# Attention score products that contract over all 128 rows of the array, the rows beyond the head filled with zeros

## The chip, the cores and the metric

The kernel runs on one core of a Trainium2 chip. The metric is the device time of one execution in microseconds; the median of three runs is compared. The profile is of one more execution of the same program.

## The reference

The program is a chain of four blocks on 4 sequences of 1024 tokens with 128 features each (a Mamba block, a mixture of 8 experts, a second block of multi-query attention and Mamba, and six layers of local attention), each followed by a layer norm. The change lies in the multi-query attention alone. It has 16 heads of 8 features and one key and one value head:

```python
def _mqa(x, wqkv, bqkv, w_attn_out, b_attn_out):      # DIM = 128, HEADS = 16, HD = 8
    b, l, d = x.shape
    qkv = x @ wqkv + bqkv
    q = qkv[..., :DIM].reshape(b, l, HEADS, HD)
    k = qkv[..., DIM:DIM + HD]
    v = qkv[..., DIM + HD:]
    scores = jnp.einsum('blhd,bmd->bhlm', q, k) / np.sqrt(HD).astype(np.float32)
    causal = jnp.tril(jnp.ones((l, l), bool))
    scores = jnp.where(causal, scores, jnp.finfo(scores.dtype).min)
    attn = jax.nn.softmax(scores, axis=-1)
    out = jnp.einsum('bhlm,bmd->blhd', attn, v).reshape(b, l, DIM)
    return out @ w_attn_out + b_attn_out
```

## The kernel before

The blocks run one after the other, each in its own part of the program, with all engines meeting between them: the first Mamba block, the experts, the attention (function `mqa`), the second Mamba block, the local layers. All activations stay in on-chip memory.

**How a score is formed.** Queries and keys are 32-bit floats. Each is split into three bf16 parts, and a score is the sum of 8 products of parts. The 8 groups (`GROUPS`) of 8 features lie under one another in the partitions: `q_all` holds in rows 0 to 63 (`KROWS` = 64) the parts of the queries in the order `Q_PART`, `keys` those of the keys in the order `K_PART`. One matmul over these rows gives the whole score. Rows 64 to 66 (`QROWS` = 67) of `q_all` hold the three bf16 parts of the row's maximum, and the same rows of `keys` hold -1, so that a product over 67 rows gives score minus maximum.

**Two passes.** The row pass (`row`) puts scores with queries on the partitions into `s_bank` (2 buffers), and VectorE takes the maximum of each (`reduce_row`, L1447). TensorE turns the maxima (`turn`), VectorE splits them into parts (`split_max`), and the sync queue loads them into rows 64 to 66 (`load_max`). The column pass (`col`) forms scores minus maxima with keys on the partitions in `t_bank` (3 buffers), ScalarE takes the exponentials (L1372), and `product` multiplies them with the values into `o_bank`. On the diagonal a matmul of `ident16` with a mask is added (L1233, L1237, L1265). `vals`, the weights of `product`, has 32 columns a tile, of which 9 are used and the others are zero.

**Order.** The unit of work is a quad `G`: 4 heads of one sequence, 16 quads in all (4 a sequence). The column pass of a quad has 12 steps (`COL_PIECES`), and the row pass of the next quad is dealt out among them (`ROW_SHARE`), its last 4 steps already serving the quad after the next. After a sequence the sums are inverted and the output projected (`epilogue`, L1292, L1299). The order of every engine is written out by hand, with semaphores.

**Set-up.** While TensorE projects queries, keys and values (L1206, L1211, L1313), GpSimd writes the -1 rows, the masks and `spread`, and later splits a part of the queries. The parts go through DRAM: `store_q`, `store_keys`, then `load_keys` (8 DMAs a half) and `load_quad`, all on the sync queue.

Of the kernel before, what the change touches and what calls it, by code (L numbers as in the profile page):

```python
# [17 lines left out]
P = 128  # L18
# [967 lines left out]
def mqa(nc, sem, X, X1, d, consts):  # L986

    ident = consts[0]
    with ExitStack() as mem:
# [17 lines left out]
        zeros = sb("zeros", [P, QUAD, P])  # L1007
# [4 lines left out]
        kf = sb("k", [P, 2, CH])  # L1012
        kp = sb("k_parts", [P, 2, 3, CH], BF16)
        keys = sb("keys", [QROWS, TOKENS], BF16)
        vals = sb("values", [P, NT, 2, 32])
        q_all = sb("q_all", [QROWS, 2, HEADS, SEQ], BF16)
# [8 lines left out]
        att_n = sb("attended_normed", [P, 2, CH])  # L1025
        qf = X1
# [52 lines left out]
        def _(sp):  # L1079
# [18 lines left out]
            def load_keys(half):  # L1098
                sp.wait_ge(k_stored[half], 16 * 4)
                at = slice(half * 4 * CH, (half + 1) * 4 * CH)  # L1100
                for g in range(GROUPS):
                    sp.dma_start(keys[g * HD:g * HD + HD, at], k_dram[K_PART[g], :, at]).then_inc(k_landed[half], 16)
# [7 lines left out]
            def load_max(G):  # L1110
                sp.wait_ge(max_step, 5 * G + 5)
                h = G % QUADS * QUAD
                for k in range(3):
                    sp.dma_start(q_all[KROWS + k:KROWS + k + 1, G // QUADS % 2, h:h + QUAD, :], m_part[:, k, :]).then_inc(max_landed, 16)
# [36 lines left out]
        def _(pool):  # L1151
            pool.memset(keys[KROWS:QROWS, :], -1.0).then_inc(zeroed, 1)
            pool.wait_ge(zeroed, 1)
            pool.memset(zeros[:, :, :], 0.0).then_inc(mask_step, 1)
            pool.memset(spread[:, :, :], 0.0).then_inc(mask_step, 1)
            pool.wait_ge(mask_step, 2)
            pool.affine_select(out=mask_row[:, :, :], in_=zeros[:, :, :], pattern=[[0, QUAD], [-1, P]], compare_op=ALU.is_ge, fill=MASKED,
# [6 lines left out]

            pool.wait_ge(k_kept, 4)
# [36 lines left out]
        def _(pe):  # L1202
# [11 lines left out]
            def row(G, k):  # L1214
# [3 lines left out]
                if n == 0:  # L1218
                    pe.wait_ge(q_kept, 2 * FIRST + CHUNKS - FIRST)
                    pe.wait_ge(mask_step, 7)  # L1220
                if k == 0:
                    pe.wait_ge(q_landed[G % QUADS], 16 * GROUPS * (b + 1))
                    pe.wait_ge(k_landed[b // 2], 16 * GROUPS)
# [3 lines left out]
                for x in range(per):  # L1227
                    h = G % QUADS * QUAD + first + x
                    key = b * SEQ + s * CH
                    ins = pe.matmul(to[:, x * size:x * size + size], lhsT=q_all[0:KROWS, b % 2, h, at:at + P], rhs=keys[0:KROWS, key:key + size],  # L1230
# [19 lines left out]
            def col(G, n, g):  # L1250
# [5 lines left out]
                if k == 0:  # L1256
                    pe.wait_ge(v_kept, 2)
                    pe.wait_ge(zeroed, 1)
# [4 lines left out]
                ins = pe.matmul(to[:, 0:size], lhsT=keys[:, key:key + P], rhs=q_all[:, b % 2, h, lo:lo + size], start=True, stop=not first)  # L1263
# [1355 lines left out]
```

## Time and profile before

| | |
|---|---|
| runs, us | 6800.24, 6805.89, 6748.65 (median 6800.24) |
| profiled execution, us | 6756.16 (span 6753.2, the rest lies around it) |
| mean granted TensorE clock | 0.919 |
| busy: TensorE, its weight loads, VectorE, ScalarE, GpSimd | 86%, 45%, 63%, 59%, 46% |
| first Mamba block | 0 to 654 us |
| experts | 654 to 1333 us |
| attention | 1333 to 2194 us |
| second Mamba block | 2194 to 3063 us |
| local layers | 3063 to 6753 us |

The busy shares are averages over stages with different limits. A granted clock of 1 is TensorE at 2.4 GHz, one of 0.50 is TensorE at 1.2 GHz; a value between is a mean of stretches at either. A matmul's entry names the rows and columns of the array that it uses, as in 64*128, and then its moving operand, as in 64x512. A 32-bit matmul stands in the records as two. PEld is the weight load that belongs to a matmul.

### The profile page before, as it was taken

The numbers are of one execution on the slowest core, as the hardware profiler recorded it, in microseconds if no ns is written. First come the engines' busy times: TensorE is split into PE (matmuls) and PEld (weight loads), VectorE is DVE, ScalarE is ACT, GpSimd is POOL, SyncE is SP. The second block draws the span as 40 slices with busy tenths as digits, with TensorE's granted clock in tenths as the row PEclk, the third lists the DMA queues.
The fourth block names the chain that finished last, engine by engine and source line by source line (L and its number), as shares of the span: only waits on it lengthen the run. The fifth ranks groups of instructions, "written<-read, shape, count | busy, mean of one in ns | idle before, by whom it ended". The sixth has DMA issues, their size and how long they took to land. (4 is left out here: it accounts for less than half of the span.)

```text
span 6753.2 us, 176565 instructions
## 1 busy us (share of the span) xinstructions
PE 5834.3 (86%) x68226; PEld 3008.9 (45%) x68448; DVE 4281.9 (63%) x6118; ACT 3998.8 (59%) x7279; POOL 3096.6 (46%) x2537
## 2 busy tenths in 40 slices
PE   6898899899998667748988988889889989888997
PEld 2333333323232222215555555555555555555554
DVE  3889111245554799877666666666666666666675
ACT  4333343425455456637777777777677767777776
POOL 2556000010000444446666666666566666666664
PEclk8999899958788778879999999999999999999998
DMA  0000000010000000022222222222222222222222
GB/s 22 1 0 0 25 0 0 4 40 14 7 14 1 4 1 0 0 76 59 59 59 77 62 56 67 70 59 59 71 62 59 59 75 58 59 71 69 59 59 58
DMA packets 180432, 269.30 MB, mean 40 GB/s; under 512 B 40831, under 2 KB 67150, under 8 KB 178638
## 3 DMA queue, kind: packets, MB, share of 16 engines
q1 hardware_dynamic: 179534, 257.11, 14.6%
q8 instruction: 590, 9.67, 0.6%
q14 instruction: 308, 2.52, 0.1%
HBM read 42.47 MB, written 12.78 MB: 8 GB/s over the span
## 5 line engine op out<-in xcount | busy, mean ns | idle before, releaser
L2279 DVE TENSOR_TENSOR d_rotated<-d_p_bank,d_rotary 128x1024 f32<-128x1024 f32 x768 | 940.3, 1224 | 950.0 <-ACT d_squares L2110 946.6
L1850 POOL TENSOR_TENSOR d_units<-d_rotated,d_inverse_norms 128x512 f32<-128x512 f32 x768 | 967.1, 1283 | 1038.7 <-ACT d_inverse_norms L2128 1038.7
L1898 PE MATMUL d_p_bank<-d_w_qkv,d_x 128*128 128x512 f32 x2304 | 1205.7, 613 | 99.0 <-issue 47.6
L1843 POOL TENSOR_TENSOR d_rotated<-d_rotated 128x512 f32<-128x512 f32 x768 | 967.7, 1274 | 339.6 <-DVE d_rotated L2279 338.9
L2110 ACT ACTIVATE d_squares<-d_p_bank 128x512 f32<-128x512 f32 x768 | 829.5, 1080 | 462.5 <-PE d_p_bank L1898 458.4
L1447 DVE TENSOR_REDUCE q_piece_max<-q_s_bank 128x1 f32<-128x512 f32 (+3 forms) x608 | 394.5, 661 | 348.2 <-PE q_s_bank L1237 184.7
L1372 ACT ACTIVATE q_probs<-q_t_bank 128x512 f32<-128x512 f32 (+3 forms) x768 | 359.8, 491 | 410.8 <-PE q_t_bank L1265 288.2
L1910 PE MATMUL d_t_bank<-ident,d_units 128*128 128x128 f32 x3072 | 435.6, 283 | 122.7 <-ACT d_q_turned L2137 112.8
L557 POOL TENSOR_TENSOR c_state_times_c<-c_state,c_c_rows 128x512 f32<-128x512 f32 x256 | 347.0, 1377 | 407.0 <-DVE c_state L658 329.2
L1910 PEld LDWEIGHTS d_t_bank<-ident,d_units 128*128 128x128 f32 x3072 | 354.1, 144 | 398.9 <-ACT d_q_turned L2137 214.7
L1953 PE MATMUL d_t_bank<-d_probs_turned,d_v_windows 64*64 64x32 f32 x24576 | 434.4, 221 | 90.1 <-issue 89.9
L1898 PEld LDWEIGHTS d_p_bank<-d_w_qkv,d_x 128*128 128x128 f32 x2304 | 374.1, 192 | 307.2 <-issue 193.5
L1953 PEld LDWEIGHTS d_t_bank<-d_probs_turned,d_v_windows 64*64 64x64 f32 x24576 | 399.6, 135 | 248.5 <-issue 248.4
L2282 DVE TENSOR_REDUCE d_square_sums<-d_squares 128x8 f32<-128x512 f32 x768 | 487.0, 675 | 0.0
L415 PE MATMUL c_y_bank<-c_state_times_c,ident 128*128 128x512 f32 x512 | 331.4, 758 | 173.7 <-POOL c_state_times_c L557 120.3
L557 POOL TENSOR_TENSOR a_state_times_c<-a_state,a_c_rows 128x512 f32<-128x512 f32 x256 | 328.6, 1305 | 263.8 <-DVE a_state L658 216.1
L1968 PEld LDWEIGHTS d_s_bank<-d_attended_turned,d_w_o 128*128 128x128 f32 x3072 | 367.3, 192 | 128.4 <-DVE d_exps L2293 63.0
L1857 POOL TENSOR_TENSOR d_exps<-d_exps,d_inverse_sums 128x512 f32<-128x512 f32 x384 | 392.5, 1043 | 13.0 <-DVE d_inverse_sums L2304 13.0
L1968 PE MATMUL d_s_bank<-d_attended_turned,d_w_o 128*128 128x128 f32 x3072 | 381.4, 277 | 11.7 <-ACT d_attended_turned L2153 10.2
L1199 POOL TENSOR_TENSOR q_attended_normed<-q_attended,q_inverse_sums 128x512 f32<-128x512 f32 x16 | 20.3, 1270 | 776.0 <-ACT q_inverse_sums L1389 776.0
L2153 ACT ACTIVATE d_attended_turned<-d_t_bank 128x512 f32<-128x512 f32 x384 | 208.4, 595 | 270.5 <-PE d_t_bank L1953 268.1
L415 PE MATMUL a_y_bank<-a_state_times_c,ident 128*128 128x512 f32 x512 | 278.7, 652 | 67.4 <-POOL a_state_times_c L557 47.9
(341 smaller groups left out, 10729.0 us busy)
## 6 DMA issues: line engine op xcount, KB each, us to landing
d_v_windows<-d_v SPq DMA_DIRECT2D x1152, 128.0 KB, 2.4
d_v_windows<-d_v SPq DMA_DIRECT2D x768, 64.0 KB, 2.0
d_w_qkv<-in_d_wqkv SPq DMA_DIRECT2D x36, 256.0 KB, 5.6
q_q_all<-q_parts_dram SPq DMA_DIRECT2D x128, 64.0 KB
rotary_of_layers<-d_rotated SPq DMA_DIRECT2D x5, 1024.0 KB, 3.9
d_rotary<-rotary_of_layers SPq DMA_DIRECT2D x10, 512.0 KB, 5.6
q_parts_dram<-q_q_parts SPq DMA_DIRECT2D x8, 384.0 KB, 3.9
d_w_o<-in_d_wo SPq DMA_DIRECT2D x6, 512.0 KB, 6.7
```

Source lines behind the costliest of these rows:

```text
L415: pe.matmul(y_bank[d][:, :], lhsT=ident, rhs=hc[:, s % 2, d, :], start=s == 0, stop=s == STATES - 1).then_inc(summed, 1)
L557: pool.tensor_tensor(hc[:, s % 2, d, :], h[:, s % 2, d, :], c_sb[:, s % 2, :], ALU.mult).then_inc(hc_ready, 1)
L1447: dve.tensor_reduce(piece_max[:, s, first:first + per, i], s_bank[n % 2][:, 0:per * size].rearrange("p (x c) -> p x c", x=per), AX.X, ALU. ...
L1843: pool.tensor_tensor(rot[:, n, 0, :], rot[:, n, 0, :], rot[:, n, 1, :], ALU.add).then_inc(rope_sum, 1)
L1850: pool.tensor_tensor(unit_qk[:, n, :, :].rearrange("p h d -> p d h"), rot[:, n, 0, :].rearrange("p (d h) -> p d h", h=8), inv_n[:, 8 * n:8 ...
L1898: pe.matmul(p_b[n % 2][:, :], lhsT=xs[i % 2][:, :], rhs=w_qkv[:, n * LANES:n * LANES + LANES], start=True, stop=True).then_inc(proj, 1)
L1910: ins = pe.transpose(t_b[n % 2][:, j * P:j * P + P], unit_qk[:, n, 2 * j:2 * j + 2, :].rearrange("p h d -> p (h d)"), ident)
L1953: ins = pe.matmul(t_b[r][g * LD:g * LD + LD, j * P + w * WINDOW:j * P + (w + 1) * WINDOW], lhsT=v_win[par][rows, w, e, :], rhs=pt[rows, e, ...
L1968: ins = pe.matmul(s_b[0][:, 0:P], lhsT=w_o[:, j, :], rhs=att_t[:, j, :], start=j == 0, stop=j == 7)
L2110: act.activation(sq[:, n % 2, :].rearrange("p (h d) -> p d h", h=8), p_b[n % 2][:, :].rearrange("p (d h) -> p d h", h=8), ACT.Square).then ...
L2279: dve.tensor_tensor(out, x, turn, ALU.mult).then_inc(rope_ready, 1)
L2282: dve.tensor_reduce(ssq[:, 8 * n:8 * n + 8], sq[:, n % 2, :].rearrange("p (h d) -> p h d", h=8), AX.X, ALU.add).then_inc(ssq_step, 1)
```

## The change

The row and column score products read all 128 partitions of `q_all` and `keys` in place of 64 and 67. For this `keys` has two copies (`slot`): copy 0, for the row pass, is zero in rows 64 to 127; copy 1, for the column pass, has -1 in rows 64 to 66 and zero in rows 67 to 127. `q_all` is zeroed in rows 64 to 127 before the maxima land in rows 64 to 66. GpSimd writes these zeros at the start, the keys are loaded twice, and three waits on `zeroed` are added and one taken away. To make room, `kf` and `zeros` lie in buffers that are used later (`att`, `inv`). No matmul is added or taken away.

```diff
-        keys = sb("keys", [QROWS, TOKENS], BF16)
+        keys = sb("keys", [P, 2, TOKENS], BF16)
-        q_all = sb("q_all", [QROWS, 2, HEADS, SEQ], BF16)
+        q_all = sb("q_all", [P, 2, HEADS, SEQ], BF16)
...
+        kf = att[:, 0, :].rearrange("p (i c) -> p i c", i=2)
+        zeros = inv[:, 0, :].rearrange("p (g c) -> p g c", g=QUAD)
...
                 for g in range(GROUPS):
-                    sp.dma_start(keys[g * HD:g * HD + HD, at], k_dram[K_PART[g], :, at]).then_inc(k_landed[half], 16)
+                    for slot in range(2):
+                        sp.dma_start(keys[g * HD:g * HD + HD, slot, at], k_dram[K_PART[g], :, at]).then_inc(k_landed[half], 16)
...
             def load_max(G):
                 sp.wait_ge(max_step, 5 * G + 5)
+                if G in (0, QUADS):
+                    sp.wait_ge(zeroed, 3 + G // QUADS)
...
-            pool.memset(keys[KROWS:QROWS, :], -1.0).then_inc(zeroed, 1)
+            pool.memset(keys[KROWS:P, :, :].rearrange("p i t -> p (i t)").bitcast(F32), 0.0).then_inc(zeroed, 1)
             pool.wait_ge(zeroed, 1)
-            pool.memset(zeros[:, :, :], 0.0).then_inc(mask_step, 1)
+            pool.memset(keys[KROWS:QROWS, 1, :], -1.0).then_inc(zeroed, 1)
+            pool.wait_ge(zeroed, 2)
+            pool.memset(q_all[KROWS:P, 0, :, :].rearrange("p h t -> p (h t)").bitcast(F32), 0.0).then_inc(zeroed, 1)
+            pool.wait_ge(zeroed, 3)
+            pool.memset(zeros, 0.0).then_inc(mask_step, 1)
...
+            pool.wait_ge(mask_step, 7)
+            pool.memset(q_all[KROWS:P, 1, :, :].rearrange("p h t -> p (h t)").bitcast(F32), 0.0).then_inc(zeroed, 1)
+            pool.wait_ge(zeroed, 4)
             pool.wait_ge(k_kept, 4)
...
+                if n in (0, QUADS * ROWS):
+                    pe.wait_ge(zeroed, 3 + b)
                 if k == 0:
                     pe.wait_ge(q_landed[G % QUADS], 16 * GROUPS * (b + 1))
-                    pe.wait_ge(k_landed[b // 2], 16 * GROUPS)
+                    pe.wait_ge(k_landed[b // 2], 32 * GROUPS)
...
-                    ins = pe.matmul(to[:, x * size:x * size + size], lhsT=q_all[0:KROWS, b % 2, h, at:at + P], rhs=keys[0:KROWS, key:key + size],
+                    ins = pe.matmul(to[:, x * size:x * size + size], lhsT=q_all[:, b % 2, h, at:at + P], rhs=keys[:, 0, key:key + size],
...
-                    pe.wait_ge(zeroed, 1)
...
-                ins = pe.matmul(to[:, 0:size], lhsT=keys[:, key:key + P], rhs=q_all[:, b % 2, h, lo:lo + size], start=True, stop=not first)
+                ins = pe.matmul(to[:, 0:size], lhsT=keys[:, 1, key:key + P], rhs=q_all[:, b % 2, h, lo:lo + size], start=True, stop=not first)
```

On GpSimd, at the start of the attention stage, before (`q_keys` is `keys`, `q_zeros` and `q_spread` are `zeros` and `spread`; sizes are partitions x elements):

```order
L1152 MEMSET q_keys 3x4096
L1154 MEMSET q_zeros 128x512 [waits q_zeroed]
L1155 MEMSET q_spread 128x128
L1157 AFFINE_SELECT q_mask_row<-q_zeros 128x512 [waits q_mask_step]
L1159 AFFINE_SELECT q_mask_col<-q_zeros 128x128
```

and after (`zeros` now lies in `q_inverse_sums`, `kf` in `q_attended`):

```order
L1155 MEMSET q_keys 64x4096
L1157 MEMSET q_keys 3x4096 [waits q_zeroed]
L1159 MEMSET q_q_all 64x8192 [waits q_zeroed]
L1161 MEMSET q_inverse_sums 128x512 [waits q_zeroed]
L1162 MEMSET q_spread 128x128
L1164 AFFINE_SELECT q_mask_row<-q_inverse_sums 128x512 [waits q_mask_step]
L1166 AFFINE_SELECT q_mask_col<-q_inverse_sums 128x128
L1169 AFFINE_SELECT q_spread<-q_spread 128x4x8 x2
L1169 AFFINE_SELECT q_spread<-q_spread 128x4x16
L1173 MEMSET q_q_all 64x8192 [waits q_mask_step]
L1177 TENSOR_TENSOR q_q_rest_pool<-q_attended,q_k_parts 128x512 [waits q_keys_kept,q_zeroed]
```

Three memsets are new, two ahead of the masks and one behind them, ahead of the split of the keys (L1177, before L1167).

On the sync queue, between the last store of queries and the first row maxima, before:

```order
L1090 DMA q_parts_dram<-q_q_parts 128x3x512 [waits q_split_step_pool] x4
L1102 DMA q_keys<-q_key_parts_dram 8x2048 [waits q_key_parts_stored1]
L1102 DMA q_keys<-q_key_parts_dram 8x2048 x7
L1114 DMA q_q_all<-q_max_parts 1x32x128 [waits q_max_split_step]
L1114 DMA q_q_all<-q_max_parts 1x32x128 x2
```

and after:

```order
L1090 DMA q_parts_dram<-q_q_parts 128x3x512 [waits q_split_step_pool] x4
L1103 DMA q_keys<-q_key_parts_dram 8x2048 [waits q_key_parts_stored1]
L1103 DMA q_keys<-q_key_parts_dram 8x2048 x15
L1117 DMA q_q_all<-q_max_parts 1x32x128 [waits q_zeroed,q_max_split_step]
L1117 DMA q_q_all<-q_max_parts 1x32x128 x2
```

Sixteen loads of keys stand where eight stood, here and once more ahead of the first loads of queries; the loads behind them are the same.

## Rows read from the trace of the kernel before

**Rows 1.** The page, part 2: granted TensorE clock in 40 equal slices, in tenths.
```profile
PEclk8999899958788778879999999999999999999998
```

**Rows 2.** Busy time by stretch: experts; attention; end of quad 4; second Mamba, 7 us.
```profile
core 0: us, PE busy (x) PEld busy (x) DVE busy (x) ACT busy (x) POOL busy (x), PEclk, DMA share, GB/s
654.00:1333.00 679.00, 615.26 (x1336) 245.31 (x1336) 131.82 (x192) 264.68 (x390) 16.25 (x15) 0.93 0.02 6
1333.00:2194.00 861.00, 815.98 (x4146) 251.65 (x4176) 430.58 (x730) 396.16 (x832) 54.28 (x58) 0.76 0.08 16
1646.91:1678.63 31.72, 30.62 (x178) 10.00 (x178) 19.90 (x35) 18.01 (x36) 2.56 (x2) 1.00 0.10 16
2571.00:2578.00 7.00, 7.00 (x9) 2.13 (x10) 7.00 (x10) 6.37 (x10) 2.95 (x2) 0.51 0.00 1
```

**Rows 3.** The same view by head quads: 0, 1, 2, 4, 5 and 14 of 16.
```profile
1402.58:1467.67 65.09, 63.75 (x244) 15.71 (x245) 26.64 (x45) 23.08 (x48) 0.00 (x0) 0.50 0.11 17
1467.67:1530.61 62.94, 61.27 (x251) 15.41 (x254) 26.46 (x44) 23.44 (x49) 0.00 (x0) 0.53 0.04 9
1530.61:1576.25 45.64, 44.13 (x250) 13.31 (x253) 25.84 (x44) 23.05 (x49) 0.00 (x0) 0.81 0.07 13
...
1622.11:1678.63 56.52, 55.08 (x266) 17.48 (x269) 27.51 (x46) 27.25 (x57) 5.09 (x4) 0.79 0.06 10
1678.63:1721.75 43.12, 41.79 (x252) 13.24 (x253) 25.85 (x44) 23.25 (x49) 0.00 (x0) 0.88 0.17 27
...
2104.05:2146.58 42.53, 41.11 (x222) 11.96 (x224) 19.66 (x34) 22.26 (x48) 0.00 (x0) 0.76 0.01 1
```

**Rows 4.** The same view: steps 0-5, 6-7, 8-11, in quads 0; 2, 3, 4.
```profile
1402.58:1432.32 29.74, 29.74 (x115) 7.37 (x115) 12.77 (x20) 11.51 (x24) 0.00 (x0) 0.50 0.00 0
1432.32:1446.62 14.30, 13.29 (x39) 2.38 (x40) 6.42 (x11) 4.78 (x8) 0.00 (x0) 0.50 0.01 2
1446.62:1467.67 21.05, 20.72 (x94) 5.96 (x93) 7.46 (x15) 6.80 (x16) 0.00 (x0) 0.50 0.34 51
1530.61:1548.36 17.75, 17.59 (x121) 6.05 (x123) 11.97 (x19) 11.61 (x25) 0.00 (x0) 1.00 0.00 1
1594.01:1602.83 8.82, 7.80 (x38) 2.11 (x39) 6.42 (x11) 5.19 (x9) 0.00 (x0) 1.00 0.01 2
1666.37:1678.63 12.26, 12.10 (x93) 4.50 (x93) 7.46 (x15) 6.67 (x16) 0.00 (x0) 1.00 0.24 40
```

**Rows 5.** TensorE instructions grouped by line and shape, quad 0 (rows*columns of the array).
```profile
L1263 PE MATMUL q_t_bank<-q_q_all,q_keys 67*128 67x512 bf16 x25 | 15.5, 620 | 0.3 <-ACT q_probs L1372 0.3
L1230 PE MATMUL q_s_bank<-q_keys,q_q_all 64*128 64x512 bf16 x24 | 14.5, 605 | 0.0
```

**Rows 6.** TensorE's timeline, three places: start us, duration us.
```profile
1364.58 0.39 PE L1230 MATMUL q_s_bank<-q_keys,q_q_all 64*128 64x128 bf16 x4 [0.78 <-ACT X L1355]
...
1644.13 2.94 PE L1299 MATMUL q_m_bank<-q_attended_normed,q_w_out 128*128 128x512 f32 x4
...
2573.49 3.78 PE L361 MATMUL c_p_bank<-c_ssm,c_w_dt 8*128 8x512 f32 x4
```

**Rows 7.** Weight loads of the attention stage by line and shape: count, busy us, mean ns.
```profile
L1230 PEld LDWEIGHTS q_s_bank<-q_keys,q_q_all 64*128 64x128 bf16 x768 | 64.9, 98 | 181.4 <-issue 116.2 <-DVE q_piece_max L1447 59.0 <-ACT X L1355 1.6
L1265 PEld LDWEIGHTS q_t_bank<-q_mask_col,q_ident 128*128 128x128 bf16 x512 | 57.7, 113 | 9.8 <-issue 7.0
```

**Rows 8.** GpSimd's timeline at the start of the attention stage: start us, duration us.
```profile
1332.96 3.50 POOL L1152 MEMSET q_keys<- 3x4096 bf16 x1 [643.62 <-POOLq L696]
1336.52 0.53 POOL L1154 MEMSET q_zeros<- 128x512 f32 x1
...
1361.26 1.15 POOL L1167 TENSOR_TENSOR q_q_rest_pool<-q_k,q_k_parts 128x512 f32<-128x512 f32 x1 [22.45 <-ACT q_k_parts L1362]
```

**Rows 9.** Sync queue's timeline: the key loads and the first row maxima.
```profile
1350.93 2.90 SPq L1102 DMA_DIRECT2D q_keys<-q_key_parts_dram  x8
...
1395.32 1.90 SPq L1114 DMA_DIRECT2D q_q_all<-q_max_parts  x3
```

More of the change, by code:

```diff
@@ L1006, in mqa @@
         mask_col = sb("mask_col", [P, P], BF16)
-        zeros = sb("zeros", [P, QUAD, P])
         spread = sb("spread", [P, QUAD, 32])
@@ L1011, in mqa @@
         qr_pool = sb("q_rest_pool", [P, 2, CH])
-        kf = sb("k", [P, 2, CH])
         kp = sb("k_parts", [P, 2, 3, CH], BF16)
-        keys = sb("keys", [QROWS, TOKENS], BF16)
+        keys = sb("keys", [P, 2, TOKENS], BF16)
         vals = sb("values", [P, NT, 2, 32])
-        q_all = sb("q_all", [QROWS, 2, HEADS, SEQ], BF16)
+        q_all = sb("q_all", [P, 2, HEADS, SEQ], BF16)
         piece_max = sb("piece_max", [P, 2, QUAD, TILES])
@@ L1151, in _ @@
         def _(pool):
-            pool.memset(keys[KROWS:QROWS, :], -1.0).then_inc(zeroed, 1)
+            pool.memset(keys[KROWS:P, :, :].rearrange("p i t -> p (i t)").bitcast(F32), 0.0).then_inc(zeroed, 1)
             pool.wait_ge(zeroed, 1)
-            pool.memset(zeros[:, :, :], 0.0).then_inc(mask_step, 1)
+            pool.memset(keys[KROWS:QROWS, 1, :], -1.0).then_inc(zeroed, 1)
[3 more added lines that the diff above has]
+            pool.memset(zeros, 0.0).then_inc(mask_step, 1)
             pool.memset(spread[:, :, :], 0.0).then_inc(mask_step, 1)
             pool.wait_ge(mask_step, 2)
-            pool.affine_select(out=mask_row[:, :, :], in_=zeros[:, :, :], pattern=[[0, QUAD], [-1, P]], compare_op=ALU.is_ge, fill=MASKED,
+            pool.affine_select(out=mask_row[:, :, :], in_=zeros, pattern=[[0, QUAD], [-1, P]], compare_op=ALU.is_ge, fill=MASKED,
                                base=0, channel_multiplier=1).then_inc(mask_step, 1)
```

## The prediction

> **What bounds the kernel now.** The change touches the attention stage alone, 861 of the 6753.2 us, so I first ask what bounds that stage. The clock line of the page shows slices of 0.5 to 0.8 in the stage, where most others stand at 0.9 [rows 1]. The busy times by stretch then give the contrast on which everything rests: the experts stage has TensorE busy for 615.26 of 679.00 us, a share of 0.91, and was granted 0.93; the attention stage has it busy for 815.98 of 861.00 us, a share of 0.95, and was granted 0.76 [rows 2]. The stage with less rest has the slower clock.
>
> The quads show that TensorE bounds the stage at either clock. Quad 0 has it busy for 63.75 of 65.09 us at 0.50, quad 2 for 44.13 of 45.64 us at 0.81; VectorE's 26.64 and ScalarE's 23.08 us of quad 0 are far below both [rows 3]. The same steps with the same work at 1.00 take 17.75, 8.82 and 12.26 us where quad 0 takes 29.74, 14.30 and 21.05 us [rows 4]. A whole quad at 1.00 is thus 38.83 us against 65.09 us: a cold microsecond holds work that takes 0.597 us warm, and 0.403 us are to be had. VectorE's 26.6 us still fit into 38.83.
>
> Why is the clock low under a busy TensorE? In quad 0 the costliest matmuls are the two score products, which use 67 and 64 of 128 rows of the array, at 620 and 605 ns [rows 5]. A second place shows the same with fewer rows: in the second Mamba stage TensorE is busy for all of 7.00 us and was granted 0.51 [rows 2], and 3.78 us of these are matmuls on 8 rows [rows 6]. The opposite is seen in quad 4: four matmul entries on all 128 rows and columns stand at 1644.13, 2.94 us in all [rows 6], and from 1646.91 to the quad's end the clock is 1.00 [rows 2], the score products being as narrow as before. So rows in use count towards the clock, besides being busy. It is an inference from three places; none of them shows rows filled with zeros. The nearest to that is the step `product`, whose weights have 9 used columns and 23 of zeros; it doesn't separate the cases.
>
> **The change, part by part.**
>
> *The score products.* Their number and their columns stay: 768 in the row pass and 768 in the column pass. What a wider product costs in itself is bounded by weight loads of either width: 98 ns for 64 rows, 113 ns for 128 rows [rows 7]. The difference of 15 ns times 1536 is 23 us if all of it lay on the path, 0 if it is the position and not the width that makes it; the streaming part goes by columns (quad 0's 620 and 605 ns for 67 and 64 rows have the same 512). I take 3 us, near the lower end, since the loads of the two widths overlap other work alike. The Trainium skill, "TensorE: Matmul & The Clock Gate", section "LDWEIGHTS (loading the stationary operand)", says that a load takes as long for 32 rows as for 128; by it the term is 0.
>
> *The clock.* If it is granted throughout, each quad loses 0.403 us for each of its cold microseconds, which are 2 x (1 - clock) x time, since the clock has two levels. From [rows 3]:
> quad 0: 65.1 cold, gain 26.3;
> quad 1 at 0.53: 59.2 cold, gain 23.8;
> quads 2, 3, 6, 7, 10 and 11, all like quad 2 (45.64 at 0.81): 17.3 cold each, gain 7.0 each, 42.0 in all;
> quads 4, 8 and 12, like quad 4 (56.52 at 0.79, it holds the epilogue): 23.7 cold, gain 9.6 each, 28.7;
> quads 5, 9 and 13, like quad 5 (43.12 at 0.88): 10.3 cold, gain 4.2 each, 12.5;
> quad 14 at 0.76: 20.4 cold, gain 8.2;
> quad 15 is warm already: 0.
> The sum is 141.5 us. Quad 5 less its 4.2 is 38.9, next to the 38.83 put together from steps, so that the two ways agree. Ahead of quad 0 the row pass runs alone, from 1364.58 [rows 6] to 1402.58; VectorE's reductions fill most of it, so I count nothing there, and I take off 3 us for the time that the clock needs to rise at the start and for a short fall at a quad's turn.
>
> *Set-up on GpSimd.* The first memset, 4096 bf16 elements a row, took 3.50 us, and one of 512 32-bit elements took 0.53 us [rows 8]. At that 1.0 ns an element (the upper bound; the bf16 one gives 0.85) the three new memsets of 4096, 8192 and 8192 elements take 4.2, 8.5 and 8.5 us. Two of them and the -1 rows stand ahead of the masks, which end near 1332.96 + 4.2 + 3.5 + 8.5 + 2.3 = 1351.5 (the 2.3 is an estimate for the small memsets and five mask steps, from the 0.53 us of one); the first row product, which now waits for them, starts at 1364.58 [rows 6]. The third ends near 1360.0, and the key split behind it starts at 1361.26, when ScalarE has kept the keys [rows 8]. So the projections hide all 21 us. The cover of the third is the thin one, 1.3 us; were it gone, the queue behind (key split, query split, stores, the maxima of quad 0) would slip by the excess.
>
> *Set-up on the sync queue.* Eight key loads took 2.90 us to issue [rows 9], and so eight more take as long, twice. The first time they push the query loads from 1353.8 to 1356.7; quad 0's eight are issued some 2.7 us later, 5 us before 1364.58. The second time they push the three maxima loads from 1395.32 [rows 9] to 1398.2; these take 1.90 us to issue, end at 1400.1 and have 2.5 us to land before the first column product at 1402.58. If the clock makes the row pass ahead of it quicker, this wait shows. I price it at 1 us, between 0 (hidden) and 2.9 (all of it).
>
> *The rest.* The waits added are for memsets at the start alone, met long before in sequence 1. The aliases are read before `att` and `inv` are first written, nearly 100 us later, and add no wait.
>
> **The sum** for the profiled execution is 6756.2 - 141.5 + 3 + 3 + 1 = 6621.7, or 6622. That execution is 44 us below the median of 6800.24 and inside the runs' spread of 57 us. Where does that spread come from? Two more quads that stay cold, as quads 0 and 1 did, cost 2 x 19 us over their present 45.64, so a good part can be this stage's own, and it would go with the change. If none of it is, the median comes to 6800.2 - 134.5 = 6666; if all is, to 6622. I forecast 6632, nearer to the lower end, since the stage was cold at 0.50 for 124 us on end, as no other was.
>
> **The rivals.**
> *A. The clock is granted nearly throughout*: 6600 to 6670, the forecast.
> *B. It is granted, but falls at each quad's turn*, where VectorE's last reductions and the turned maxima leave TensorE short of work: steps 6 and 7 have it busy for 7.80 of 8.82 us even at 1.00, the loosest of the three groups [rows 4]. For it speaks that each quad, even quad 5, had such a fall in the trace (10.3 us cold). If this stays in quads 0 to 13, 14 x 4.2 = 59 us are not gained: 6632 + 59 = 6691, and 6670 to 6735 with more falls. Against it: those falls come where the narrow products alone run.
> *C. Zeros or rows don't count*, and the low clock has another cause, such as the waits between single matmuls. Nothing changes but 4 us of set-up and loads: 6760 on the profiled execution's time, 6804 by the median. The three places above speak against it for rows, none for zeros. The Trainium skill, "TensorE: Matmul & The Clock Gate", section "What's actually happening", says that the ratio is set by how busy the engine has been; it names no rows. By that rule quad 0, busy for 98% of its time, would have been at full clock, and the trace disagrees with 0.50; a rule without rows would give C's time.
> *D. Slower: the wider product is dearer and the clock stays.* [...] To be over 1% slower it needs 44 ns a product, three times what the rows show.
>
> **How the numbers follow.** Chances: A 0.70, B 0.13, C 0.12, D 0.05. One per cent of the median is 68 us, about what a measurement of this kernel can tell from no change, so that faster begins below 6732: A and nearly all of B, 0.82. C and most of D lie within 1%: 0.15. Slower by more: 0.03. The range goes from 6590 (A, with the row pass ahead of quad 0 and the second Mamba stage's clock falling out well) to 6735 (the end of B), and leaves C and D out, 0.17.
>
> **What would show it.** In the changed kernel's trace the score products stand as 128*128, quads 2, 5, 6 and 9 take 38 to 40 us each and are alike, quad 0 goes from 65.09 to about 40 us, quad 4 from 56.52 to 47, and the stage's clock from 0.76 to 0.97 or more. The stage then ends some 135 us sooner after its start. The first column product comes at 1401 to 1404 if the set-up is hidden. A first row product later than 1366 would show the memsets on the path. If quads still take 43 us, B holds; if quad 0 stays at 65 us with 128*128 products, C; if the warm steps take more than 17.75, 8.82 and 12.26 us, D. The forecast is wrong if the clock looks at data and not at rows, or if a fall of the clock elsewhere, in the second Mamba stage, takes back what is gained.

## The result and the profile after

The changed kernel takes 6582.57 us (median of 4 runs, 6569.89 to 6585.02), the kernel before in the same comparison 6792.07 us (6748.65 to 6805.89). The ratio is 0.9698, with an interval of 0.9652 to 0.9745: 3.0% faster, by 209.5 us. The forecast was 6632 us, a gain of 168 us, with a range of 6590 to 6735. The result lies 7.4 us below the lower end.

The profiled execution took 6583.13 us, with a span of 6581.1 us against 6753.2 us; this pair is 172 us apart and not 209.5, since the profiled execution of before was a short one among its runs. The clock line of the page shows the attention stage (slices 9 to 12 of 40) at 0.8 and three times 0.9, where it had 0.5 to 0.8 [rows 1]:

```profile
PEclk8999899989997887889999999999999999999998
```

The same stretches as in [rows 2] and [rows 3]: attention stage, then quads 0, 1, 2 and 4. Columns: from:to, us, busy time of PE, PEld, DVE, ACT, POOL, then granted clock, DMA share and GB/s.

```profile
1335.60:1996.00 660.40, 591.20 (x4176) 236.36 (x4176) 420.32 (x730) 377.33 (x832) 73.63 (x61) 0.95 0.10 21
1412.21:1446.66 34.45, 32.64 (x245) 13.00 (x244) 24.78 (x45) 21.44 (x48) 0.00 (x0) 0.98 0.07 14
1446.66:1481.06 34.40, 32.56 (x253) 12.95 (x252) 24.63 (x44) 21.83 (x50) 0.00 (x0) 1.00 0.18 34
1481.06:1515.83 34.77, 32.57 (x253) 12.93 (x252) 24.64 (x44) 22.04 (x50) 0.00 (x0) 1.00 0.07 16
1550.22:1591.29 41.07, 39.17 (x269) 16.16 (x268) 26.24 (x46) 26.32 (x58) 5.11 (x4) 1.00 0.06 13
```

The stage went from 861.0 us at 0.76 to 660.4 us at 0.95. This is 200.6 us, and the other stages together are 29 us longer in this execution than in the one before, 23 of them in the local layers: 3773.7 us before, 3797.0 us after. (In the trace of before their first instruction is at 2979.5 us, not at the 3063 of the table ahead; the second Mamba stage is 785.5 us.) In two later profiles the same layers took 3802.8 us before and 3780.4 us after, so they spread by more than those 23 us, and the change doesn't touch them. The quads are alike at 34.4 us (one with an epilogue, such as quad 4, at 41.07), and that is the surprise: the forecast had 38.8 us for a warm quad. The steps of [rows 4] show that the warm quad itself became shorter. Where 17.75, 8.82 and 12.26 us at full clock stood, there now stand

```profile
1481.06:1496.47 15.41, 15.18 (x123) 6.25 (x122) 11.25 (x19) 10.97 (x26) 0.00 (x0) 1.00 0.01 2
1531.24:1539.48 8.24, 6.82 (x39) 1.84 (x38) 6.29 (x11) 5.09 (x10) 0.00 (x0) 1.00 0.01 2
1580.55:1591.29 10.74, 10.54 (x94) 4.84 (x93) 7.09 (x15) 6.25 (x16) 0.00 (x0) 1.00 0.21 47
```

Clock and rows in use can't do that, since both stretches were at 1.00. Something else shortens a warm quad by 4.4 us. I looked for it in the spacing of single matmuls. Before, in a warm stretch of step 6 (start us, duration us, engine, line; in brackets the idle time before and what ended it):

```profile
1597.31 0.09 PEld L1230 LDWEIGHTS q_s_bank<-q_keys,q_q_all 64*128 64x128 bf16 x1 [0.23 <-issue]
1597.32 0.39 PE L1230 MATMUL q_s_bank<-q_keys,q_q_all 64*128 64x512 bf16 x1
...
1597.63 0.10 PEld L1263 LDWEIGHTS q_t_bank<-q_q_all,q_keys 67*128 67x128 bf16 x1 [0.23 <-issue]
1597.63 0.39 PE L1263 MATMUL q_t_bank<-q_q_all,q_keys 67*128 67x512 bf16 x1
```

and after, in a warm stretch likewise:

```profile
1482.01 0.10 PEld L1242 LDWEIGHTS q_s_bank<-q_keys,q_q_all 128*128 128x128 bf16 x1 [0.36 <-DVE q_piece_max L1458]
1482.01 0.39 PE L1242 MATMUL q_s_bank<-q_keys,q_q_all 128*128 128x512 bf16 x1
1482.02 0.10 PEld L1274 LDWEIGHTS q_t_bank<-q_q_all,q_keys 128*128 128x128 bf16 x1
1482.23 0.38 PE L1274 MATMUL q_t_bank<-q_q_all,q_keys 128*128 128x512 bf16 x1
1482.24 0.10 PEld L1276 LDWEIGHTS q_t_bank<-q_mask_col,q_ident 128*128 128x128 bf16 x1
1482.45 0.22 PE L1276 MATMUL q_t_bank<-q_mask_col,q_ident 128*128 128x128 bf16 x1
```

The reader is to look at the loads (PEld). Before, the load for the next product begins 0.31 us after the start of the matmul ahead of it (1597.32 to 1597.63), and its own matmul begins with it: products of 512 columns stand 0.31 us apart here and 0.33 at the next one (1597.96). After, the load begins 0.01 us after the start of the matmul ahead (1482.01, 1482.02), is over while that matmul streams, and the next one follows at 0.22 us. The load is as long as ever, 0.10 us; it lies under the matmul ahead of it. Over the whole stage the weight loads grouped by line and shape say the same. Before, beside L1230's 116.2 us of idle time ended by "issue" [rows 7], stood these:

```profile
L1263 PEld LDWEIGHTS q_t_bank<-q_q_all,q_keys 67*128 67x128 bf16 x768 | 79.5, 104 | 228.0 <-issue 117.6 <-ACT q_probs L1372 107.7
...
L1237 PEld LDWEIGHTS q_s_bank<-q_mask_row,q_ident 128*128 128x128 bf16 x384 | 33.2, 101 | 87.9 <-issue 87.9
```

After, the row product (L1242, which was L1230), the column product (L1274, which was L1263) and the row mask (L1249, which was L1237) have next to nothing of it:

```profile
L1274 PEld LDWEIGHTS q_t_bank<-q_q_all,q_keys 128*128 128x128 bf16 x768 | 74.6, 97 | 162.4 <-ACT q_probs L1383 132.9 <-issue 6.8
L1242 PEld LDWEIGHTS q_s_bank<-q_keys,q_q_all 128*128 128x128 bf16 x768 | 68.2, 98 | 141.5 <-DVE q_piece_max L1458 105.3 <-issue 16.2
...
L1249 PEld LDWEIGHTS q_s_bank<-q_mask_row,q_ident 128*128 128x128 bf16 x384 | 38.0, 99 | 7.4
```

This idle time is a sign and not the price: 321.7 us of it in the three groups stood for some 66 us of the stage, as is worked out below. Nor did every exposed load go. The value product uses 128 rows as its neighbours do, but 32 columns and 32-bit weights, and in the changed kernel its load still begins 0.32 us after the start of the matmul ahead:

```profile
1482.61 0.39 PE L1242 MATMUL q_s_bank<-q_keys,q_q_all 128*128 128x512 bf16 x1
1482.93 0.16 PEld L1290 LDWEIGHTS q_o_bank<-q_probs,q_values 128*32 128x32 f32 x8 [0.23 <-issue]
```

The set-up, on the other hand, was not hidden. GpSimd's memsets of the stage's start, VectorE's casts beside them, TensorE's first row product and the sync queue:

```profile
1342.75 6.92 POOL L1159 MEMSET q_q_all<- 64x8192 f32 x1
...
1353.71 7.14 POOL L1173 MEMSET q_q_all<- 64x8192 f32 x1
```

```profile
1345.16 4.79 DVE L1434 CAST q_q_parts<-q_q_rest 128x512 bf16<-128x512 f32 x1
...
1352.38 0.43 DVE L1446 CAST q_k_parts<-q_q_rest 128x512 bf16<-128x512 f32 x1
...
1354.75 6.38 DVE L1434 CAST q_q_parts<-q_q_rest 128x512 bf16<-128x512 f32 x1
```

```profile
1379.45 0.58 PE L1242 MATMUL q_s_bank<-q_keys,q_q_all 128*128 128x128 bf16 x4 [12.95 <-DMA q_q_all<-q_parts_dram]
```

```profile
1362.78 5.59 SPq L1103 DMA_DIRECT2D q_keys<-q_key_parts_dram  x16
1368.47 5.77 SPq L1108 DMA_DIRECT2D q_q_all<-q_parts_dram  x16
```

Two casts of one and the same form took 4.79 and 6.38 us where 0.43 us is usual. Each began inside a memset of 6.92 or 7.14 us and ended 0.28 us after that memset did (1349.95 beside 1349.67; 1361.13 beside 1360.85). The parts of the queries came late to DRAM, and TensorE then waited 12.95 us for the loads of `q_all`. The first row product stands 43.8 us after the stage's start (1335.62), where it was 31.6 us before.

### The profile page after: what moved, and what is told of

It is laid out like the page before. It is cut to its first block and busy times, and to the rows that moved or that the text cites. A ratio compares the mean times of both kernels' runs of the same rounds, so it can differ in the third digit from the quotient of the medians.

```text
span 6581.1 us, 176810 instructions
## 1 busy us (share of the span) xinstructions
PE 5641.2 (86%) x68448; PEld 3000.9 (46%) x68448; DVE 4274.9 (65%) x6118; ACT 3981.7 (61%) x7279; POOL 3115.9 (47%) x2540
## 5 line engine op out<-in xcount | busy, mean ns | idle before, releaser
L1383 ACT ACTIVATE q_probs<-q_t_bank 128x512 f32<-128x512 f32 (+3 forms) x768 | 341.6, 491 | 237.3 <-PE q_t_bank L1276 167.9
L1458 DVE TENSOR_REDUCE q_piece_max<-q_s_bank 128x1 f32<-128x512 f32 (+3 forms) x608 | 373.7, 657 | 167.8 <-PE q_s_bank L1249 81.1
L1939 PE MATMUL d_s_bank<-d_k_turned,d_q_turned 64*32 64x64 f32 x24576 | 300.6, 226 | 29.9 <-issue 29.9
```

## The experiments

Two theories were put up against each other for what the clock doesn't explain (theory L: a load hides only between matmuls that use the rows alike; theory W: only loads of all 128 rows hide), and rivals for the clock itself. In what follows "cold" are the microseconds at 0.50 that follow from a stretch's mean clock, 2 x (1 - clock) x time. "First column product" is counted from the stage's start, and a warm quad is the spacing of VectorE's `q_row_max`. All values are of the profiled executions. That of setup_only, 6872.26 us, was the longest of its ten runs, and that of before one of the shorter ones, so where it matters the medians are given too.

| kernel | rows used, row pass / column pass | stage us (clock) | cold us | first column product us | warm quad us |
|---|---|---|---|---|---|
| before | 64 / 67 | 861 (0.76) | 412 | 69.6 | 38.8 |
| before, again | 64 / 67 | 913 (0.70) | 542 | 69.6 | 38.8 |
| setup_only | 64 / 67 | 941 (0.69) | 591 | 83.0 | 38.8 |
| both64 | 64 / 64 | 1176 (0.53) | 1095 | 83.6 | none |
| row64_col128 | 64 / 128 | 733 (0.94) | 95 | 83.2 | 38.7 |
| rows67 | 67 / 67 | 682 (0.91) | 129 | 80.9 | 34.5 |
| rows67, again | 67 / 67 | 671 (0.93) | 98 | 81.5 | 34.5 |
| rows96 | 96 / 96 | 667 (0.93) | 91 | 80.5 | 34.5 |
| row128_col67 | 128 / 67 | 667 (0.93) | 91 | 81.3 | 34.5 |
| after | 128 / 128 | 660 (0.95) | 61 | 76.6 | 34.4 |
| after, again | 128 / 128 | 665 (0.94) | 86 | 81.2 | 34.4 |

**The kernel before once more**, with no edit, to see whose spread its runs have.

> The kernel before, profiled once more, to see how much two profiles of one program differ and where. If the spread of its runs (6748.65 to 6805.89 us) is the attention stage's own clock, the attention stage (861.1 us in the first profile, 412 us of it at 0.50) moves by tens of us and the local layers (3773.6 us) stay; if it is not, the attention stage repeats within 5 us and another stage moves.

It took 6835.12 us in a run of its own. The stage and the local layers:

```profile
1332.00:2245.20 913.20, 867.15 (x4146) 258.20 (x4176) 432.78 (x730) 397.35 (x832) 54.45 (x60) 0.70 0.07 15
...
3030.60:6833.00 3802.40, 3342.99 (x60416) 2123.22 (x60608) 2536.45 (x3917) 2659.23 (x4880) 2333.91 (x1947) 0.97 0.25 65
```

The stage alone is 52 us longer than in the first profile. Its granted clock is 0.70 in place of 0.76, so a good part of the spread of the kernel before is the clock of this one stage. The local layers, which were expected to stay, are 29 us longer as well (3802.4 beside 3773.7). After the change the runs lie within 15 us.

**The set-up alone.** The memsets and the second copy of the keys stay; both products go back to their rows.

```diff
-pe.matmul(..., lhsT=q_all[:, b % 2, h, at:at + P], rhs=keys[:, 0, key:key + size],
+pe.matmul(..., lhsT=q_all[0:KROWS, b % 2, h, at:at + P], rhs=keys[0:KROWS, 0, key:key + size],
-pe.matmul(..., lhsT=keys[:, 1, key:key + P], rhs=q_all[:, b % 2, h, lo:lo + size], ...)
+pe.matmul(..., lhsT=keys[0:QROWS, 1, key:key + P], rhs=q_all[0:QROWS, b % 2, h, lo:lo + size], ...)
```

> The changed kernel with its whole set-up (zeros, two copies of the keys, waits, aliases), but the products read 64 rows (row pass) and 67 rows (column pass) as before. This prices the set-up alone. Theory: the first row product comes 12 us later after the stage's start than before (43.9 against 31.6 us), and nothing is given back by a quicker row pass, so the first column product is some 9 us later and the time 6800 us, 0 to +0.3%. Rival (the set-up is hidden, and the 12 us come from the wide products): no delay of the first row product, 6792 us. The warm steps 0-5 of a quad stay at 17.75 us.

6813.22 us (6775.31 to 6872.26), a ratio of 1.0063 [1.0022, 1.0104] to the kernel before. Set-up costs time and gives nothing. 0 to 0.3% was expected. The first row product came 43.7 us after the stage's start, as in the changed kernel, so the 12 us of delay are the set-up's and not the wide products'. A cold quad and a warm one of it:

```profile
1332.80:2274.30 941.50, 882.76 (x4146) 260.21 (x4176) 444.67 (x730) 397.86 (x832) 73.69 (x61) 0.69 0.07 15
1546.60:1612.20 65.60, 63.92 (x250) 15.84 (x252) 26.50 (x44) 23.59 (x49) 0.00 (x0) 0.50 0.04 9
1734.55:1773.40 38.85, 37.51 (x251) 12.68 (x253) 25.88 (x44) 23.27 (x50) 0.00 (x0) 1.00 0.18 29
```

**67 rows in both passes.** Setup_only with `q_all[0:QROWS, ...]` and `keys[0:QROWS, 0, ...]` in the row product. The three rows added hold the maximum in one operand and, in this copy of the keys, zeros in the other.

> Both passes read 67 rows: the row pass goes from 64 to 67, the column pass stays. Theory L (a weight load is hidden under the matmul before it only if both use the array's rows in the same way, and over 64 rows count as all): the row products of 512 columns are followed after 216 ns warm and not 319 ns, a quad at 1.00 takes 34.4 us and not 38.8, a quad at 0.50 some 60.7 us and not 65.1; the clock, with 3 more rows, stays near 0.8, so the attention stage comes to 770 to 800 us and the time to about 6720 us. Rival W (only loads of all 128 rows are hidden or quicker): 319 ns and 38.8 us stay, attention stage about 865 us, time about 6795 us.

6603.00 us (6592.98 to 6615.09), ratio 0.9703 [0.9629, 0.9778]. Three more rows in one of the two products give nearly all of the gain. Half of the expectation was missed: the quads came out as theory L has them, but the clock did not stay near 0.8 (682 us and 0.91 for the 770 to 800 us expected). Cold time fell from 591 to 129 us. Three rows were added and the matmuls moved closer together, and this run can't tell which of the two freed the clock. Stage, first quad, a warm quad:

```profile
1337.30:2019.40 682.10, 616.15 (x4146) 244.47 (x4176) 423.64 (x730) 378.81 (x832) 73.53 (x61) 0.91 0.09 21
1418.20:1469.80 51.60, 50.37 (x244) 18.68 (x244) 26.30 (x45) 22.50 (x48) 0.00 (x0) 0.57 0.06 13
1504.30:1539.20 34.90, 32.65 (x251) 13.06 (x252) 24.66 (x44) 22.08 (x50) 0.00 (x0) 1.00 0.08 15
```

The warm quad is 34.9 us in these rows, against 38.85 us in setup_only, both at 1.00: only the row product differs, 64 rows or 67. (This one is quad 2, which takes 0.4 us more than its neighbours; the usual spacing is 34.5 us.) This settles that 4 us of a warm quad are not clock. It also shows that the width as such isn't it either, as 67 rows do what 128 do.

**64 rows in the row pass, 128 in the column pass.** The changed kernel with the row product of setup_only.

> The row pass reads 64 rows as before, the column pass all 128. Theory L (loads hidden only between matmuls that use the rows alike) with a clock that follows the rows in use: the spacing behind a 512-column row product stays at 319 ns warm, a quad at 1.00 stays at 38.8 us, but the clock rises from 0.76 to 0.9 or more in the stage, so the attention stage takes 690 to 760 us and the time is about 6650 us. Rival (all of the gain is in hidden loads and the clock rises only because the engine rests less): clock near 0.8 and about 6780 us.

6661.67 us (6654.36 to 6672.23), ratio 0.9793 [0.9717, 0.9869]. The stage from its first column product on, at 0.98, with warm quads of 38.7 us, is the counterpart: the clock is there and the loads are exposed.

```profile
1418.90:2069.00 650.10, 612.05 (x3916) 206.48 (x3975) 387.83 (x659) 383.65 (x816) 20.34 (x17) 0.98 0.06 11
```

```profile
L1242 PEld LDWEIGHTS q_s_bank<-q_keys,q_q_all 64*128 64x128 bf16 x768 | 62.4, 94 | 159.5 <-issue 84.1 <-DVE q_piece_max L1458 69.9
...
L1249 PEld LDWEIGHTS q_s_bank<-q_mask_row,q_ident 128*128 128x128 bf16 x384 | 32.1, 97 | 70.2 <-issue 70.2
```

Next to setup_only, whose warm quads have the same length, only the rows of the column product differ, 67 or 128. Cold time falls from 591 to 95 us, and the medians from 6813.22 to 6661.67 us, by 152 us. So rows in use do count for the clock, filled with zeros or not. (Some of TensorE's records are missing in this trace, so the quads were read from VectorE.)

**64 rows in both passes.** The row and column products over `0:KROWS`. The column product thus leaves out the rows of the maximum, which is then not subtracted ahead of the exponential. No instruction is added or taken away.

> The changed kernel with both passes on 64 rows; the column product leaves out rows 64 to 66, so the row's maximum isn't subtracted before the exponential. It asks whether the clock follows the rows in use or only how densely the matmuls stand. By theory L (loads hidden between matmuls that use the rows alike) row and column products are alike again, so a 512-column product followed by a product of the other pass is spaced 216 ns warm (427 ns cold), while the masks and value products, on 128 rows, still lose some 100 ns at each switch; a quad at 1.00 takes 35 to 38 us. If the clock follows density alone, the stage is warm from quad 1 on as with 67 rows (attention stage below 720 us). If rows in use count, and 64 rows count as half, the clock stays at 0.8 or less and the attention stage takes 780 us or more.

7082.64 us in one run. Almost the whole stage is cold although TensorE is busy for 96% of it:

```profile
1333.50:2509.30 1175.80, 1127.56 (x4176) 299.22 (x4176) 447.40 (x730) 409.75 (x832) 73.56 (x62) 0.53 0.06 12
1554.10:1623.00 68.90, 67.89 (x253) 17.02 (x252) 26.49 (x44) 24.03 (x49) 0.00 (x0) 0.50 0.04 8
```

Next to setup_only it has 3 rows less in the column product, but its cold quads are also longer (68.9 against 65.6 us), since more loads lie open, so it is a weaker witness for the clock than row64_col128 is. Its loads hold a control for the other cause. The column mask (L1276, 128 rows) stands behind the column product. Behind one of 67 rows its load waits 8.3 us for "issue" in the whole stage (setup_only), behind one of 64 rows 160.7 us (setup_only first, then both64):

```profile
L1276 PEld LDWEIGHTS q_t_bank<-q_mask_col,q_ident 128*128 128x128 bf16 x512 | 60.6, 118 | 10.6 <-issue 8.3
```

```profile
L1276 PEld LDWEIGHTS q_t_bank<-q_mask_col,q_ident 128*128 128x128 bf16 x512 | 53.7, 105 | 173.8 <-issue 160.7
```

And 64 rows beside 64 hide their loads. In one of the few warm stretches of this run the load for the next product begins with the matmul ahead of it, and the products stand 0.22 us apart:

```profile
1720.00 0.38 PE L1242 MATMUL q_s_bank<-q_keys,q_q_all 64*128 64x512 bf16 x1
1720.00 0.09 PEld L1274 LDWEIGHTS q_t_bank<-q_q_all,q_keys 64*128 64x128 bf16 x1
...
1720.22 0.38 PE L1274 MATMUL q_t_bank<-q_q_all,q_keys 64*128 64x512 bf16 x1
```

**128 rows in the row pass, 67 in the column pass.**

> The row pass on 128 rows, the column pass on 67 as before the change. Theory L: all loads hidden, since both count as all rows; a quad at 1.00 takes 34.4 us; clock warm from quad 0 or 1 on; attention stage 660 to 680 us, between the changed kernel (660.4) and the one with 67 rows in both (682.1). Rival W (loads are hidden by the exact match of the rows, or by 128 only): quads of 36 to 39 us, since 128 and 67 alternate.

6584.66 us in one run, the stage 667.0 us and warm quads of 34.5 us: the time of the changed kernel, and what theory L has. Loads of 67 rows and of 128 hide under each other.

**How many rows does the clock want?** 96 rows in both products, 67 rows once more, and the changed kernel beside them.

> Both passes on 96 rows. A quad at 1.00 takes 34.4 us as with 67 and with 128. It asks whether rows beyond 64 still count for the clock one by one. If the clock counts the rows in use, the first quad is warm sooner than with 67 rows (51.6 us, 14% of it warm) and nearly as soon as with 128 (34.5 us, 97% warm). If the rows count by blocks of 32, or all above 64 alike, the first quad is as with 67 rows, up to where in time it falls, which differs from run to run.

> The kernel with 67 rows in both passes once more, to see whether its cold first quad (51.6 us) repeats or was the luck of one execution. If it repeats, 67 rows bring the clock up later than 128 do; if the first quad is near 35 us, no difference between the two is shown. All later quads at 34.5 us as before.

> The changed kernel itself once more, beside the one with the quiet set-up, for a comparison on one chip and for the spread. The spread of the kernel before was its attention stage (861 and 913 us in two profiles); with the stage warm throughout it should be gone: the attention stage repeats within 3 us of 660.4, and what differs between runs is the local layers (3797 us in the first profile).

One run each of 6564.91 (96 rows) and 6567.90 us (67 rows); the changed kernel has, in that comparison, a median of 6569.56 us (6565.10 to 6581.77), ratio 0.9704 [0.9675, 0.9732]. This was inconclusive. Quad 0, counted between first column products, took 51.6 us with 67 rows in one profile and 38.4 us in the other, 35.7 us with 96 rows, 34.5 and 34.6 us with 128. The order fits a count row by row, but two profiles of one kernel differ by more than the kernels do. The changed kernel itself didn't repeat within the 3 us expected: its stage took 665.2 us where it had 660.4. All of that lies ahead of the first column product, at 81.2 us after 76.6, with a clock of 0.58 after 0.72 up to there; from there on the two profiles have 583.95 and 583.79 us.

**The set-up in pieces.** Both memsets of `q_all` cut into 16 pieces of 512 elements, so that VectorE's casts may get in between.

```diff
-pool.memset(q_all[KROWS:P, 0, :, :]....bitcast(F32), 0.0).then_inc(zeroed, 1)
+for x in range(16):
+    ins = pool.memset(q_all[KROWS:P, 0, :, :]....bitcast(F32)[:, x * 512:x * 512 + 512], 0.0)
+ins.then_inc(zeroed, 1)
```

> The changed kernel with its two memsets of 8192 elements cut into 16 of 512 elements each, on the same engine, in the same place and order. In the changed kernel two casts on VectorE beside them took 4.79 and 6.38 us where they took 0.43 us before. Theory: a cast in VectorE's quick mode can't run while a GpSimd instruction has the port that they share, and waits for the end of that instruction; with pieces of about 0.5 us the casts take at most 1.1 us, the first row product comes at 34 to 37 us after the stage's start (43.9 in the changed kernel, 31.6 before), and the first column product some 6 to 9 us sooner than 76.6 us. Rival (VectorE is starved by the memory traffic as such): the casts stay at 4 us and more.

6587.05 us in one run. Half a miss: the first cast began among the pieces and was held for 5.39 us all the same, up to 0.28 us after the last of them; the second took 0.68 us only. The first row product came 38.3 us after the stage's start (34 to 37 expected) and the first column product after 75.5 us.

```profile
1345.47 5.39 DVE L1438 CAST q_q_parts<-q_q_rest 128x512 bf16<-128x512 f32 x1
...
1355.49 0.68 DVE L1438 CAST q_q_parts<-q_q_rest 128x512 bf16<-128x512 f32 x1
```

**The second copy of the keys later.** `load_keys` takes the copy as an argument, with a semaphore of its own for the second; this one is issued behind the queries of quads 0 and 1.

```diff
-load_keys(0)
+load_keys(0, 0)
...
+load_keys(0, 1)
```

> The changed kernel with the loads of the second key copy moved on the sync queue behind the first two quads of queries, and those of the second half of the keys behind the first maxima. Theory: the doubled key loads cost 2.7 us on the way to the first row product, so it comes at 41 us after the stage's start (43.9 in the changed kernel), and the first column product 2 to 5 us sooner than 76.6 us. Rival (the landing of the queries waits for the whole DMA traffic, not for the queue): no difference.

6569.99 us in one run, stage 656.7 us. The first row product came 38.0 us after the start in place of 43.8 and 44.0 in the two profiles of the changed kernel, and the first column product after 72.7 us in place of 76.6 and 81.2. The casts were held as before, for 4.79 and 6.38 us.

**The version from it all.** Keys_later, and both memsets of `q_all` moved to places where VectorE casts nothing.

```diff
-pool.memset(q_all[KROWS:P, 0, :, :]....bitcast(F32), 0.0).then_inc(zeroed, 1)
 ...  # masks and spread
+pool.wait_ge(q_step, 8)
+pool.memset(q_all[KROWS:P, 0, :, :]....bitcast(F32), 0.0).then_inc(zeroed, 1)
 ...  # GpSimd's share of the query splits
+pool.wait_ge(max_step, 5)
+pool.memset(q_all[KROWS:P, 1, :, :]....bitcast(F32), 0.0).then_inc(zeroed, 1)
```

> The changed kernel with its set-up put where no VectorE cast runs: GpSimd zeroes the first half of the queries' rows only after VectorE has split its part of queries and keys, and the second half only after the first maxima are split; the second key copy is loaded later, as in keys_later. Theory: both casts take 0.43 us again, the first row product comes 32 to 34 us after the stage's start (43.9 in the changed kernel), the first column product at 62 to 66 us (76.6), the quads stay at 34.4 us, so the attention stage takes about 648 us (660.4) and the time is 10 to 12 us below the changed kernel's, about 6572 us. Rival (the queries' landing sets the first row product anyway): first row product still later than 40 us after the start, no gain over keys_later (656.7 us in the stage).

6559.31 us (6548.12 to 6572.02), ratio 0.9689 [0.9660, 0.9719], and 10.3 us below the changed kernel in the same comparison (whose runs begin at 6565.10, so that the two overlap). The first column product came after 67.0 us, 1 us later than the 62 to 66 expected. The stage, one of the casts, the first row product (30.8 us after the start):

```profile
1333.80:1983.60 649.80, 595.88 (x4176) 236.37 (x4176) 411.06 (x730) 377.40 (x832) 72.41 (x61) 0.95 0.10 22
```

```profile
1343.42 0.43 DVE L1439 CAST q_q_parts<-q_q_rest 128x512 bf16<-128x512 f32 x1
```

```profile
1364.63 0.40 PE L1246 MATMUL q_s_bank<-q_keys,q_q_all 128*128 128x128 bf16 x4 [0.78 <-ACT X L1371]
```

## Why the prediction failed by its range and held by its sign

The stage's 200.6 us can be laid out with row64_col128 as the step between. Its row from the first column product on stands above, cut at 1418.90, 83.3 us after the stage's start; those of before and after are

```profile
1402.58:2194.00 791.42, 757.36 (x3949) 227.02 (x3977) 389.43 (x659) 385.60 (x816) 20.32 (x16) 0.77 0.05 9
```

```profile
1412.21:1996.00 583.79, 542.25 (x3978) 213.11 (x3976) 370.16 (x659) 366.68 (x816) 20.37 (x16) 0.98 0.06 12
```

| part | from | to | us |
|---|---|---|---|
| set-up, up to the first column product | 69.6 (before) | 83.3 (row64_col128) | +13.7 |
| clock, from there to the end | 791.4 (before, 0.77) | 650.1 (row64_col128, 0.98) | -141.3 |
| loads, from there to the end | 650.1 | 583.8 (after, 0.98) | -66.3 |
| row pass ahead of quad 0, loads and clock | 83.3 | 76.6 (after) | -6.7 |

The last row is mostly luck of one execution: the second profile of the changed kernel has 81.2 us there. The loads' row doesn't depend on it, since from the first column product on the two profiles agree to 0.2 us. The medians say the same: row64_col128 stands at 0.9793 of the kernel before and the changed kernel at 0.9698, some 65 us less.

- *What bounds the kernel now*: held. TensorE bounds every quad before and after; VectorE's 24.6 us and ScalarE's 21.8 us lie under 34.4.
- *The clock*: held, and by its size, 141.5 us forecast and 141.3 measured. That it agrees to 1 us is luck, since another profile of the kernel before has 52 us more in this stage. The inference that rows in use count is borne out by setup_only against row64_col128 (column rows 67 and 128: 0.69 and 0.94, with warm quads alike), and so is the open point, zeros; both64 (64 rows, 0.53) fits. The 0.403 us for each cold microsecond holds: 364 cold us in before's 791.4, 26 in row64_col128's 650.1, and 338 x 0.403 = 136.
- *The score products*: this is the step that failed. It took the durations of the loads, 98 and 113 ns, as the bounds of what width could cost, and came to +3 us from 0 to 23. It held on to the remark that the loads of both widths overlap other work alike. They don't: what changes is where the load stands, and the term is -66 us from the first column product on, outside its bounds and of the other sign. The hint stood in the very row it used: L1230's loads had 116.2 us of idle time ended by "issue" [rows 7], more than they were busy. The loads of 128 rows beside it had 7.0. "Issue" is what is left when no semaphore is to blame, and 116.2 us of it in a stage whose bound is TensorE is a cost to be explained.
- *Set-up on GpSimd*: failed. The durations were near (6.92 us for 8192 elements, 8.5 assumed; 3.51 for 4096), but they were put beside the projections only, and nobody asked which of VectorE's instructions lie beside them. The held casts and, behind them, the stores and loads of the queries moved the first row product to 1379.45; setup_only shows the same delay without the wide products, and quiet, with the memsets elsewhere, is without it. The prediction's own mark for it, a first row product later than 1366, showed it.
- *Set-up on the sync queue*: mis-sized. Keys_later gained 5.8 us at the first row product, where the loads of the keys were put at 2.9 us, and at the first column product 3.9 or 8.5 us, by which profile of the changed kernel it is set against, where 1 us was put. With GpSimd's part this makes the +13.7 us at the first column product where the sum had 1. Quiet takes it back: its first row product comes after 30.8 us, before's after 31.6.
- *From the profiled time to the median*: the median forecast counted on part of the spread being the stage's own and going away. It did: the spread went from 57 to 15 us.
- *The rivals*: B, falls at each quad's turn, doesn't show (quads at 1.00). C fell with row64_col128. D's dearer product is refuted: spacing fell from 0.32 to 0.22 us, and a product's record starts at most 0.01 us after that of its load where the load is exposed (1597.31 and 1597.32), not behind its end.
- *The sum*: forecast -134.5 us on the profiled time, measured -173.0. The terms differ by -69 (loads), -7 (row pass ahead of quad 0, counted at nothing), +13 (set-up), -3 (clock, where 3 us of falls had been taken off) and +29 (the other stages, counted at nothing), together -37; 1 us more lies outside the span. Without the other stages the miss would have been nearly twice as large, and that they were longer is luck.
- Set against the marks: quads of 38 to 40 us expected, 34.4 found; quad 0 about 40 and 34.45; quad 4 47 and 41.07; the first column product at 1401 to 1404 and 1412.21; a clock of 0.97 or more, 0.95 found, with 0.98 from the first column product on and 0.72 ahead of it.

The Trainium skill, "TensorE: Matmul & The Clock Gate", section "Step-by-step: what each phase is for", says that weight loads are pulled ahead of matmuls in flight where the row groups don't conflict or the load goes to the background weight buffer. The traces show such a pull for 64 beside 64, 67 beside 67, 67 beside 128 and 128 beside 128 rows (0.01 us after the matmul's start or less), and none for 64 beside 67 or 128 (0.31 us), nor for the value product's 128*32 in 32 bits behind 128*128 (0.32 us). Which of the page's two conditions fails there, no run here shows.

What stays open: whether rows between 64 and 128 count one by one for the clock, and why the boundary for the loads lies between 64 and 67 rows. No run used fewer than 64 rows, or 65 or 66. It is open too how much of the clock that rows67 won came from the three rows and how much from the closer spacing.

## What to carry to other kernels

Look at the row counts of neighbouring matmuls, not only at each one's: where a product over 64 rows alternates with wider ones on a busy TensorE, fill its operands with zeros to the wider count, and read the gain ahead of time from two rows, the granted clock under a busy engine and the weight loads' idle time ended by "issue". The second is a sign and not a price: count the loads that lie open, at 0.10 us each. When an edit only adds work on an idle engine, list the instructions of the other engines in that very stretch. A term bounded by durations alone is not bounded.

## What the runs showed of the hardware that was not expected

- A weight load went under the matmul ahead of it only where both used the array alike: 64 rows beside 64, or 67 and 128 in any mixture, but not 64 beside 67 or 128, and not the value product's 32 columns of 32-bit weights behind 128 columns of bf16. Exposed, it costs about 0.10 us behind a matmul of 512 columns: 0.32 against 0.22 us from start to start.
- A busy TensorE alone doesn't bring the clock; the rows in use count: 0.53 with TensorE busy for 96% of the time and score products of 64 rows, 0.98 at 93% and 128 rows. Zeros in the operands count as rows (setup_only and row64_col128, cold time 591 and 95 us).
- A memset on GpSimd holds VectorE's cast to bf16 for as long as it runs: 4.79 and 6.38 us for 0.43. The Trainium skill, "SBUF — State Buffer", section "🔬 SBUF: two separate sides", calls the port pair that the two engines share an exclusive lock for a whole instruction, and the trace agrees. A run of memsets back to back can hold the cast through many of them: 5.39 us with pieces of 512 elements, but once only 0.68 us.
- Not every instruction of VectorE is held: the 32-bit subtraction ahead of the first cast, at 1344.43 within the same memset, took 0.69 us, as it does elsewhere.
